# A transformer attention kernel: two of four head groups turn all their probabilities by DMA, x is kept in a ring of five buffers, and VectorE copies the turned factors

### What does this kernel compute?

```python
def gnn(h, adj, Wq, Wk, Wv, Wo):                 # h: (32, 256, 512)
    q, k, v = split_heads(h @ Wq.T), split_heads(h @ Wk.T), split_heads(h @ Wv.T)
    a = jnp.einsum('bhnd,bhmd->bhnm', q, k) * D ** -0.5 + (adj + adj)[:, None]
    row_nonzero = jnp.any(a != 0, axis=-1, keepdims=True)
    p = jax.nn.softmax(jnp.where(row_nonzero, a, -jnp.inf), axis=-1)
    p = jnp.where(jnp.isnan(p), 0.0, p)
    o = jnp.einsum('bhnm,bhmd->bhnd', p, v).transpose(0, 2, 1, 3).reshape(B, N, D)
    return o @ Wo.T

out = x + gnn(jnp.maximum(layernorm(x), 0.0), adj, Wq, Wk, Wv, Wo)
```

### Which lines change?

Two groups of a batch (c = 1 and 3) send all four heads through the float16 and DMA way; groups 0 and 2 go on sending three and turning the last on TensorE. x is loaded once, into a ring of five buffers, and the residual is written into that buffer. The copy of the turned factors moves from ScalarE to VectorE, behind the logits of steps 2, 6, 10 and 14. VectorE inverts the sums ahead of its logits in every fourth step, GpSimd spreads the factors ahead of its split, ScalarE rounds the activations at the end of steps 5 and 9, and TensorE turns the activations ahead of the values and the projection of its step. Semaphore counts follow.

```diff
-XJ = (0, 1, 2)
-YJ = tuple(j for j in range(HC) if j not in XJ)
-NX, NY = len(XJ), len(YJ)
+Y_C = (0, 2)
+YJ = HC - 1
+X_BEFORE = [sum(not (c in Y_C and j == YJ) for c in range(NC) for j in range(HC) if HC * c + j < h) for h in range(H + 1)]
+X_HEADS = X_BEFORE[H]
+X_RING = 5
...
-        xs = sb("xs", [P, 2, NU, D])
+        xs = sb("xs", [P, X_RING, NU, D])
         xn = sb("xn", [P, NU, D])
-        x_res = sb("x_res", [P, 2, NU, D])
...
         def by_dma(h):
-            return NX * (h // HC) + XJ.index(h % HC)
+            return h % HC != YJ or h // HC not in Y_C
...
         def round_h_steps(t):
-            return (9, 12) if t.first else (6, 10)
+            return (9, 12) if t.first else (5, 9)
...
(SyncE)
-                    if s == 0 and later(t, 3):
-
-                        sp.wait_ge(xn_ready, NU * t.batch(2))
-                        sp.dma_start(xs[:, t.par(3)], xv[t.batch(3)]).then_inc(x_in[t.par(3)], 16)
...
-                    if s == 4 and t.cur:
-
-                        sp.wait_ge(out_done[t.par(0)], 16 * NU * t.half(0) + 16 * NU)
-                        sp.dma_start(x_res[:, t.par(0)], xv[t.batch(0)]).then_inc(xres_in[t.par(0)], 16)
+                    if s == 2 and later(t, 3):
+                        b = t.batch(3)
+
+                        need(sp, out_done[b % 2 ^ 1], 16 * NU * ((b - X_RING) // 2 + 1))
+                        sp.dma_start(xs[:, b % X_RING], xv[b]).then_inc(x_in[b % X_RING], 16)
...
(GpSimd)
                 for s in range(H):
-                    split_probs(t, s)
                     if s == 0 and t.prev:
                         spread_norm(t, -1, NC - 1)
                     if s % 4 == 0 and s >= 4 and t.cur:
                         spread_norm(t, 0, s // 4 - 1)
+                    split_probs(t, s)
...
(ScalarE)
-            def take_norm(t, d, c):
-                act.wait_ge(norm_turned, NC * t.batch(d) + (c + 1))
-
-                need(act, o_ready, NC * t.batch(d) + c)
-                a.activation(norm_t[:], ps[:, PV_BANK, N:2 * N], ACT.Copy).then_inc(norm_taken, 1)
...
-                    if s == 2 and t.prev:
-                        take_norm(t, -1, NC - 1)
-                    if s % 4 == 2 and s >= 6 and t.cur:
-                        take_norm(t, 0, s // 4 - 1)
-                    if later(t, 2) and s in round_h_steps(t):
-                        k = round_h_steps(t).index(s)
-                        take_h(t, 2, k, aux_after("h", t.batch(2), k))
...
                     exp_rows(t, s + 2)
                     round_probs(t, s + 1)
+                    if later(t, 2) and s in round_h_steps(t):
+                        k = round_h_steps(t).index(s)
+                        take_h(t, 2, k, aux_after("h", t.batch(2), k))
...
(VectorE)
+            def take_norm(t, d, c):
+
+                dve.wait_ge(norm_turned, NC * t.batch(d) + (c + 1))
+
+                need(dve, o_ready, NC * t.batch(d) + c)
+                v.tensor_copy(norm_t[:], ps[:, PV_BANK, N:2 * N]).then_inc(norm_taken, 1)
+
             def take_probs_t(t, d, c):
+                if c not in Y_C:
+                    return
...
+                    if s % 4 == 3 and t.cur:
+                        invert(t, 0, s // 4)
                     if s % 4:
                         logit_rows(t, (s + 3) // 4, *LOGITS[s % 4])
-                    if s % 4 == 3 and t.cur:
-                        invert(t, 0, s // 4)
+                    if s == 2 and t.prev:
+                        take_norm(t, -1, NC - 1)
+                    if s % 4 == 2 and s >= 6 and t.cur:
+                        take_norm(t, 0, s // 4 - 1)
...
(TensorE)
             def turn_probs(t, d, c):
+                if c not in Y_C:
+                    return
...
             def values(t, d, c):
-                for k in range(NX):
-                    pe.wait_ge(pt16_in[c % 2][k], 16 * (2 * t.batch(d) + (c // 2 + 1)))
+                for k in range(HC):
+                    if by_dma(HC * c + k):
+                        pe.wait_ge(pt16_in[c % 2][k], 16 * (turns_of(t.batch(d), c, k) + 1))
                 pe.wait_ge(norm_taken, NC * t.batch(d) + (c + 1))
...
+                    if later(t, 2) and s in turn_h_steps(t):
+                        turn_h(t, 2, turn_h_steps(t).index(s))
                     if s == 3 and t.prev:
                         values(t, -1, NC - 1)
                     if t.cur and s >= 4 and s % 4 == 3:
...
                     project(t, s)
                     if s % 4 == 0:
                         scores(t, s // 4 + 1)
-                    if later(t, 2) and s in turn_h_steps(t):
-                        turn_h(t, 2, turn_h_steps(t).index(s))
```

More of the change, by code:

```diff
@@ L118, in emit @@
         v_lo = sb("v_lo", [P, 2, NU, D], F16)
-        v_y = sb("v_y", [P, 2, NU, NC, NY, HD])
+        v_y = sb("v_y", [P, 2, NU, NC, HD])
         logits = sb("logits", [P, 4, NU, N])
@@ L129, in emit @@
         o_norm = sb("o_norm", [P, 2, N])
-        probs_t = sb("probs_t", [P, 2, NY, NU, N])
-        p16 = sb("p16", [P, 2, NX, 2, NU * N], F16)
-        pt16 = sb("pt16", [P, 2, NX, 4 * NU, P], F16)
+        probs_t = sb("probs_t", [P, 2, NU, N])
+        p16 = sb("p16", [P, 2, HC, 2, NU * N], F16)
+        pt16 = sb("pt16", [P, 2, HC, 4 * NU, P], F16)
         o_hi = sb("o_hi", [P, 2, NC, N], F16)
@@ L144, in emit @@
         w_in = [sem(f"w_in{w}") for w in range(4)]
-        x_in = [sem(f"x_in{i}") for i in range(2)]
+        x_in = [sem(f"x_in{i}") for i in range(X_RING)]
         adj_in = [sem(f"adj_in{i}") for i in range(2)]
-        xres_in = [sem(f"xres_in{i}") for i in range(2)]
         out_done = [sem(f"out_done{i}") for i in range(2)]
@@ L180, in emit @@
         p_split = sem("p_split")
-        pt16_in = [[sem(f"pt16_in{i}{k}") for k in range(NX)] for i in range(2)]
+        pt16_in = [[sem(f"pt16_in{i}{k}") for k in range(HC)] for i in range(2)]
         v_hi_ready = sem("v_hi_ready")
@@ L199, in by_dma, with x_count, turns_of @@
         def by_dma(h):
-            return NX * (h // HC) + XJ.index(h % HC)
[L203 to L208, removed]
+            return h % HC != YJ or h // HC not in Y_C
+        def x_count(b, h):
+            return X_HEADS * b + X_BEFORE[h]
+        def turns_of(b, c, k):
+            cs = [x for x in range(NC) if x % 2 == c % 2 and by_dma(HC * x + k)]
+            return len(cs) * b + len([x for x in cs if x < c])
         AUX_USES = [("h", 0, 0), ("h", 0, 1)]
         for b in range(-1, NB + 1):
-            slot_uses = [(0, y_key(b, -1)), (4, ("y", b, 0)), (8, ("y", b, 1)), (12, ("y", b, 2)),
+            slot_uses = [(0, ("y", b - 1, NC - 1)), (4, ("y", b, 0)), (8, ("y", b, 1)), (12, ("y", b, 2)),
                          (13, ("row", b + 1))]
@@ L216, in emit @@
             for at, key in sorted(slot_uses):
-                if 0 <= key[1] < NB and not (key[0] == "y" and NY == 0):
+                if 0 <= key[1] < NB and not (key[0] == "y" and key[2] not in Y_C):
                     AUX_USES.append(key)
@@ L313, in _ @@
             load_w(3, wo_d)
-            for i in range(2):
-                sp.sem_inc(out_done[i], 16 * NU)
             def turn(t, s):
                 d, h = head(t, s)
-                if d is None or h % HC not in XJ:
+                if d is None or not by_dma(h):
                     return
-                c, k = h // HC, XJ.index(h % HC)
-                sp.wait_ge(p_split, NC * NX * t.batch(d) + by_dma(h) + 1)
+                c, k = h // HC, h % HC
+                sp.wait_ge(p_split, x_count(t.batch(d), h) + 1)
                 need(sp, pv_done, NC * t.batch(d) + (c - 1))
@@ L350, in slot @@
                         sp.wait_ge(pj_taken[u], pj_taken_at(t, 4 + u))
-                        sp.dma_start(ov[t.batch(-1)][:, u, :], x_res[:, t.par(-1), u, :])\
+                        sp.dma_start(ov[t.batch(-1)][:, u, :], xs[:, t.batch(-1) % X_RING, u, :])\
                           .then_inc(out_done[t.par(-1)], 16)
@@ L356, in _ @@
             for i in range(2):
-                sp.wait_ge(out_done[i], 16 * NU * (NB // 2 + 1))
+                sp.wait_ge(out_done[i], 16 * NU * (NB // 2))
         @block.gpsimd
@@ L379, in layernorm @@
                 for u in range(NU):
-                    g.tensor_scalar(xn[:, u, :], xs[:, t.par(d), u, :], neg_mean[:, u:u + 1],
+                    g.tensor_scalar(xn[:, u, :], xs[:, t.batch(d) % X_RING, u, :], neg_mean[:, u:u + 1],
                                     rstd[:, u:u + 1], ALU.add, ALU.mult).then_inc(xn_ready, 1)
@@ L394, in split_probs @@
                 d, h = head(t, s)
-                if d is None or h % HC not in XJ:
+                if d is None or not by_dma(h):
                     return
-                c, k = h // HC, XJ.index(h % HC)
-                pool.wait_ge(p_hi, NC * NX * t.batch(d) + by_dma(h) + 1)
+                c, k = h // HC, h % HC
+                pool.wait_ge(p_hi, x_count(t.batch(d), h) + 1)
```

(68 more changed lines are left out.)

### Where does the old version spend its time?

One profiled execution on the slowest core, in us unless ns is written; L12 is line 12 of the kernel. 1 busy time (PEld: TensorE's weight loads), 2 busy tenths in 40 slices (PEclk: granted clock), 3 DMA queues, 4 the chain that ended last, 5 costly groups with the idle time before them and its releaser, 6 DMA issues.

```text
span 1101.7 us, 34625 instructions
## 1 busy us (share of the span) xinstructions
PE 1071.4 (97%) x11852; PEld 716.0 (65%) x11852; DVE 896.1 (81%) x3218; ACT 923.4 (84%) x3089; POOL 743.8 (68%) x936
## 2 busy tenths in 40 slices
PE   6789999999999999999999999999999999999987
PEld 5556666666766666666666766666766666666643
DVE  6778888888888888888888888888888888888784
ACT  3488888888888888888888888888988888888884
POOL 1266776677767677677667777667776766767665
PEclk9899999999999999999999999999999999999998
DMA  6167887766777776788877788877777868777866
GB/s 229 39 116 144 161 169 150 159 142 148 156 170 160 150 151 141 153 164 167 146 159 145 153 155 166 156 152 145 150 156 167 159 149 164 133 152 140 139 124 143
DMA packets 443118, 165.84 MB, mean 151 GB/s; under 512 B 408128, under 2 KB 416320, under 8 KB 442944
## 3 DMA queue, kind: packets, MB, share of 16 engines
q1 hardware_dynamic: 442944, 163.64, 73.0%
HBM read 46.14 MB, written 16.78 MB: 57 GB/s over the span
## 4 chain that ended last, share of the span: by engine, by line
PE 93%; DVE 2%; POOL 1%; ACT 1%; DMA 1%; issue 1%; POOLq 0%; SPq 0%; DVEq 0%; ACTq 0%
PE ps L955 60%; PE ps L973 9%; PE ps L1025 6%; PE ps L1020 6%; PE ps L986 5%; PE ps L999 4%; PE ps L838 3%; DVE w_max L603 1%; POOL p L400 1%; DMA w_nat<-in_L_gnn_Wq 1%; ACT probs L492 1%; PE ps L1036 1%; PE ps L850 0%; DMA pt<-p 0%; DVE w_lo L643 0%
## 5 line engine op out<-in xcount | busy, mean ns | idle before, releaser
L400 POOL TENSOR_TENSOR p<-probs,p 128x512 f16<-128x512 f32 x384 | 445.3, 1160 | 301.0 <-ACT p L505 301.0
L683 DVE CUSTOM_DVE_ANT_0 logits<-ps,adj_s,sigma 128x256 f32<-128x256 f32 x1024 | 433.3, 479 | 102.7 <-PE ps L973 102.7
L492 ACT ACTIVATE probs<-logits,row_min 128x256 f32<-128x256 f32 x1024 | 506.3, 500 | 1.2 <-DVE row_min L683 0.7
L955 PE MATMUL ps<-ht_hi,w_hi 128*128 128x256 f16 x1024 | 280.4, 274 | 1.6 <-DVE q_lo L736 1.2
L955 PE MATMUL ps<-ht_hi,w_lo 128*128 128x256 f16 x1024 | 279.7, 273 | 0.0
L955 PE MATMUL ps<-ht_lo,w_hi 128*128 128x256 f16 x1024 | 279.7, 273 | 0.0
L505 ACT ACTIVATE p<-probs 128x512 f16<-128x512 f32 x384 | 237.6, 619 | 0.0
L492 ACT ACTIVATION_READ_ACCUMULATOR probs<-logits,row_min 128x1 f32 x1024 | 198.2, 194 | 0.0
L1020 PE MATMUL ps<-probs_t,v_y 128*32 128x256 f32 x512 | 135.4, 387 | 0.0
L955 PEld LDWEIGHTS ps<-ht_hi,w_hi 128*128 128x128 f16 x1024 | 100.3, 98 | 37.0 <-issue 25.3
L720 DVE COPY probs_t<-ps 128x512 f32<-128x512 f32 x128 | 88.2, 689 | 32.5 <-PE ps L986 32.3
(11 more groups left out here) (90 smaller groups left out, 1943.2 us busy)
## 6 DMA issues: line engine op xcount, KB each, us to landing
xs<-in_x SPq DMA_DIRECT2D x32, 512.0 KB, 4.0
x_res<-in_x SPq DMA_DIRECT2D x32, 512.0 KB, 3.9
out<-x_res SPq DMA_DIRECT2D x64, 256.0 KB, 2.4
adj_raw<-in_adj SPq DMA_DIRECT2D x32, 256.0 KB, 4.3
pt<-p SPq DMA_TRANSPOSE x384, 3.1
w_nat<-in_L_gnn_Wq SPq DMA_DIRECT2D x1, 1024.0 KB, 6.0
w_nat<-in_L_gnn_Wk SPq DMA_DIRECT2D x1, 1024.0 KB, 8.3
w_nat<-in_L_gnn_Wv SPq DMA_DIRECT2D x1, 1024.0 KB, 10.5
```

Of the source, the lines that this page charges most:

```text
L400: g.tensor_tensor(p16[:, c % 2, k, 1], probs[:, h % 4].rearrange("p u n -> p (u n)"), p16[:, c % 2, k, 0], ALU.subtract).then_inc(p_split, 1)
L492: e = a.activation(probs[:, h % 4, u, :], logits[:, h % 4, u, :], ACT.Exp, bias=row_min[:, t.par(d), u, h:h + 1], scale=-1.0, accum_out=ro ...
L683: v.tensor_tensor_reduce(out=logits[:, h % 4, u, :], in0=ps[:, S_BANK + h % HC, N * u:N * u + N], in1=adj_s[:, t.par(d), u, :], scale=sigm ...
L955: m = mm(o, l, r, start=start, stop=stop)
```

### What were the times without the change?

| what | before |
|---|---|
| time, median of 3 runs | 1099.92 us (1098.54 to 1100.93) |
| the profiled execution's own time | 1103.56 us |
| its span | 1101.7 us |
| granted TensorE clock, mean | 0.99 |
| busy in the span: TensorE, VectorE, ScalarE, GpSimd | 97%, 81%, 84%, 68% |
| DMA transposes, DMA queue's share | 384, 73.0% |
| one batch in the steady stage (507.86 to 540.53 us) | 32.67 us |
| busy in it: TensorE, VectorE, ScalarE, GpSimd; DMA share | 32.67, 27.19, 28.50, 23.22 us; 0.80 |

### Did it help?

New time over old: 1.0107, so slower.

The changed kernel takes 1111.43 us (median, 1111.15 to 1112.16) against 1099.77 us: a ratio of 1.0107, 95% interval 1.0090 to 1.0125. It is slower by 1.1%. Its profiled execution took 1111.64 us with a span of 1109.9 us, 8.2 us above the span before. The profiled execution of the kernel before (1103.56 us) was 3.8 us above its median, so the two traces show 8.2 of the 11.7 us between the medians.

The account below looks back on a forecast made before the run. TensorE was taken to bound the kernel; 1.6 us saved minus a 1.05 us wait left 0.55 us in each of some 30 batches, 16 us, giving 1084 us, 8 in 10 between 1058 and 1102.

Parts of the forecast that it names:

- a saving of 1.6 us per batch on TensorE: In two of four groups, transposes (0.44 us) and cheaper value products (0.36 us) save TensorE 2 x (0.44 + 0.36) us.
- TensorE sets the pace, and other engines have room: Steady stage: TensorE is busy all 32.67 us of a batch; ScalarE 28.50, VectorE 27.19, GpSimd 23.22 us, DMA share 0.80.
- The float32 transposes go: On TensorE, in two of four groups, the four float32 transposes disappear, saving 0.44 us each time.
- The value products of the two groups become as cheap as the scores: On TensorE, all-float16 value products in two groups cost 0.77 us instead of 1.13 in all.
- One wait of 1.05 us per batch: Third group: VectorE's residual, logits and copy take 2.33 us; TensorE has 1.29 us of work, then waits about 1.05.
- The copies of the other groups are just in time: Outside a slot's third group, VectorE's copies of the turned factors were counted as just in time.
- The sum: Per batch 1.6 - 1.05 = 0.55 us won, in some 30 batches 16 us, giving 1084 us.
- Without that wait: Without TensorE's wait for the copy in the third group, the kernel would take about 1052 us.
- the strongest way to slower: Copies late in all groups: 1.05 plus 0.3 in each of three others, 1.95 us against 1.6, 1111 us; slower 0.08.

### Why was the prediction wrong?

The forecast was 1084 us, faster; measured were 1111.4 us, slower. It added up a saving of 1.6 us per batch on TensorE and one wait of 1.05 us. The saving was sized too high by 0.3 us, the wait too low by 0.2 us, and two late copies that were put at nothing cost another 0.2 us. These three terms, which failed in size, turn the 0.55 us to be won per batch into 0.17 us lost. The main cause of the slowdown is that the copy of the turned factors stands on VectorE behind a residual and three logit units that are themselves released by TensorE, so that TensorE waits 1.19 us for it in every batch. With the copy alone put back on ScalarE the kernel took 1076.9 us, against 1102.3 of the kernel before timed beside it; with only the copy for the values of step 11 moved ahead of the residual, still on VectorE, 1084.6 us.

- **TensorE sets the pace, and other engines have room: right.** With the copy on ScalarE TensorE was busy for 595.83 of 600 us and a batch took 31.76 us, with GpSimd busy for 25.5 us of it and a DMA share of 0.85 to 0.89. The added splits and DMA transposes did not hold it up.
- **The float32 transposes go, 2 x 0.44 us: right.**
- **The value products of the two groups become as cheap as the scores, 0.77 us instead of 1.13, saving 2 x 0.36 us: wrong in size.** This is one failed step. By the starts on TensorE ("start to start" below), from the first value product to the next projection product, an all-float16 group takes 0.80 us and a mixed one took 1.01. The 0.11 us by which the following products looked longer in the chain was not a cost of the float32 products: the all-float16 group still has it.

The all-float16 group of the changed kernel, and the mixed one of the kernel before; read the first and the last start of each:

```profile
515.62 0.43 PE L1027 MATMUL ps<-pt,v_hi 128*32 128x256 f16 x8
515.84 0.32 PE L1027 MATMUL ps<-pt,v_lo 128*32 128x256 f16 x4
515.95 0.43 PE L1027 MATMUL ps<-pt,v_hi 128*32 128x256 f16 x8
516.16 0.32 PE L1027 MATMUL ps<-pt,v_lo 128*32 128x256 f16 x4
516.42 0.28 PE L955 MATMUL ps<-ht_hi,w_hi 128*128 128x256 f16 x1
```

```profile
515.70 0.30 PE L1025 MATMUL ps<-pt,v_hi 128*32 128x256 f16 x3
...
516.72 0.28 PE L955 MATMUL ps<-ht_hi,w_hi 128*128 128x256 f16 x1
```

The saving of the transposes and the value products together is therefore not 1.6 but 0.88 + 2 x 0.21 = 1.30 us per batch.

- **One wait of 1.05 us per batch, in front of the values of step 11 (the third group of a slot): right in place and mechanism, low in size.** This is the third term that failed. From the last projection product's start to the first value product's start it was 0.31 us (532.08 to 532.39) and is 1.57 (531.34 to 532.91): 1.26 lost, 0.21 more than forecast. The idle time of 1.19 shows most of it; the rest is the overlap of 0.07 us between the rows of neighbouring products, which a start after a wait doesn't have. The hand-over from the copy's end to the first value product took 0.14 us, not 0.05.
- **The copies of the other groups are just in time, at no cost: wrong.** This is the second failed step. None leaves a large gap, but two come too late for the value products to start in the shadow of the products before them. From the last projection product's start to the first value product's, the values of step 15 went from 0.31 to 0.38 us in most batches, those of step 3 from 0.20 to 0.34; only those of step 7 kept 0.20. Together 0.21 us. With the copy on ScalarE they are back at 0.31 and 0.20, so it is the copy that they wait for.

The values of step 15 in the changed kernel, in a usual batch (475.17 - 474.79 = 0.38) and in one of the few longer ones (540.93 - 540.45 = 0.48):

```profile
474.79 0.38 PE L955 MATMUL ps<-w_hi,ht_lo 128*128 128x512 f16 x1
475.17 0.30 PE L1027 MATMUL ps<-pt,v_hi 128*32 128x256 f16 x3
...
540.45 0.38 PE L955 MATMUL ps<-w_hi,ht_lo 128*128 128x512 f16 x1
540.93 0.30 PE L1027 MATMUL ps<-pt,v_hi 128*32 128x256 f16 x3
```

- **The sum.** Saved 1.30, lost 1.26 + 0.21 = 1.47: 0.17 us more in a usual batch, where 0.16 is measured (32.83 against 32.67; with the few longer batches the mean is 32.85). The forecast had 0.55 less. One error of 0.3 us and two of 0.2, all on the same side and each repeated some 30 times, are over 20 us.
- **Without that wait the kernel would take about 1052 us: wrong.** With the copy on ScalarE the wait and the two late copies are gone, and it took 1076.9. The saving is 1.30 us and not 1.6, and another wait comes up, in front of the float32 transposes of step 12, which costs 0.38 us from start to start: 1.30 - 0.38 = 0.92 us, and 0.91 is measured (31.76 against 32.67).
- **The ends of the program: left out of the forecast.** From the last steady residual to the end the changed kernel needs 82.2 us instead of 76.7. Of these 5.4 us, 2.9 are in the last stretch, behind the residual of the last batch but one (17.8 us instead of 14.9). With three heads through DMA in every group it is back at 14.9, so the fourth head's way causes it. The last group of four now sends one head more through rounding, splitting and transposing, and the last transfer that the end waits for leaves 5.7 us into the stretch (1097.79 - 1092.08) instead of 3.9 (1090.74 - 1086.80). What the rest of the 2.9 us is made of was not separated. The other 2.5 us are in the two batches ahead of it, where the wait for the copy is there too (with the copy on ScalarE these two take 30.89 and 29.30 us; in the changed kernel they take 32.27 and 32.07, before 31.79 and 30.05). What won 2.2 us at the start was not looked into.

The end of the changed kernel's chain:

```profile
1097.79 3.16 DMA pt<-p
1100.95 0.24 issue
1101.20 0.86 PE ps L1027 x24
1102.06 3.75 PE ps L927 x9
```

The prediction named as the strongest way to slower that the copies come late in all groups, with 1.95 us lost against 1.6 saved and 1111 us. Its total is that of the measurement by luck: late copies cost 1.47 us in three groups, 0.21 of it in the two others and not 0.3 each, against 1.30 saved, and the end of the program came on top.

That TensorE's order lengthens the wait is shown apart. The change put four activation transposes (0.44 us) ahead of the projection that releases the residual; with them alone put back behind it, the wait was 0.75 us and the kernel took 1097.0 us.

The Trainium skill, page Perfetto Trace Analysis, section Identifying Performance Opportunities, says that a gap which repeats on the engine that should be saturated can mean that there isn't enough SBUF or PSUM for the next tile, as with too few buffers. Here the gap of 1.19 us repeats in every batch and no buffer is short: the same kernel with one copy moved ahead in VectorE's own order lost it. The Trainium skill's page Perfetto Trace Analysis, in Optimizing Scalar/DVE Operations, speaks of VectorE or ScalarE causing bubbles on other engines without being saturated, and says that breaking up instructions may then help. The trace shows such bubbles, with VectorE busy for 27.2 of 32.9 us; what helped here was another order, and no run broke up an instruction.

### What carries over to other kernels?

When a small instruction moves to another engine, ask what that engine does right ahead of it and who releases that. If the work ahead is released by the very engine that will wait, the path (here 0.66 + 1.21 + 0.41 us and the hand-overs) is paid against whatever that engine has left to do (1.29 us), however idle the new owner is on average. And take the price of a piece of pipelined TensorE work from start to start of its neighbours, not from the pieces of the chain, and count a hand-over that comes at the last moment as a cost.

### What did the runs show of the hardware?

- Value products whose copy ended only just ahead of them stood 0.34 and 0.38 us, start to start, behind the last projection product, where with an early copy it was 0.20 and 0.31. The last projection product's row (0.27 and 0.38 us) leaves 0.07 us of idle time in the first case and none in the second; the other 0.07 us of each are lost overlap, which no idle time shows.
- After a wait for the copy, a group that starts with both float16 and float32 products began 0.26 us behind the copy's end (copy from 516.37 for 0.42 us, first product at 517.05), an all-float16 group 0.14 us (532.35 for 0.42, first product at 532.91). Why the two differ was not tested: the mixed group also waits for one more thing, the fourth head's turned probabilities.
- 24 float16 products over four column strips take 0.80 us, and 18 of them with two float32 products (four rows of 0.38 us) 1.01: the float32 rows start among the float16 ones (515.73 to 516.40 beside 515.70 to 516.26), so float32 in one strip runs beside float16 in the others, and replacing it saves 0.21 us, far less than its 1.5 us of busy rows suggest.
